# Loading the tail's weights one tile earlier, and moving four waits, in an FFN with adapters

### Which function is being tuned?

```python
# x (8,128,512); W_gate, W_up (1376,512); W_down (512,1376); adapters of rank 16, one of 16 for each batch row
def lora_add(base, inp, A, B):
    Ab, Bb = A[0][lora_indices], B[0][lora_indices]
    t = jnp.einsum('bri,bni->bnr', Ab, inp)
    return base + jnp.einsum('bor,bnr->bno', Bb, t) * 0.5
gate = lora_add(jnp.einsum('bnh,fh->bnf', x, W_gate), x, A_gate, B_gate)
up = lora_add(jnp.einsum('bnh,fh->bnf', x, W_up), x, A_up, B_up)
act = jax.nn.silu(gate) * up
down = lora_add(jnp.einsum('bnf,hf->bnh', act, W_down), act, A_down, B_down)
w = dequantize_int4(weight_q, scale, zero_point, 128)
out = x + jnp.einsum('bsi,oi->bso', down, w) + bias
```

### Which lines change?

Wait for p3_done: the four loads of w_tail and the four gathers of B_down now ask for one sum tile fewer, and wl_raw and wl_lo lie where tile 9's weights were; wl_hi, which lies on tile 10's, is written once tile 10 is done. Both casts of wl_hi and both subtractions for wl_lo stand ahead of the work on td. TensorE's wait for the last unit but one stands at the first matmul that reads it. Weight tile 2 is loaded without a wait; tile 3 waits for the second gather of B, tile 4 for A_down's. One subtraction on VectorE moves from ahead of unit 2 to unit 4. In tile 4, the silu follows the third copy. The load of bias follows those of zs.

```diff
--- before.py
+++ after.py
@@ -122,10 +122,10 @@
         wd_raw = [at(f"wd_raw{n}", p, [P, FM, P], F32) for n, p in enumerate(slots)]
         wd_lo = [at(f"wd_lo{n}", p, [P, FM, P], F32R) for n, p in enumerate(slots)]
         wd_hi = [at(f"wd_hi{n}", p, [P, FM, P], F32R, part) for n, p in enumerate(slots)]
-        zs_in = [at(f"zs_in{n}", p, [P, 2, H], F32, 2 * part) for n, p in enumerate(("xraw", "weights"))]
+        zs_in = [at("zs_in0", "xraw", [P, 2, H], F32, 2 * part), at("zs_in1", "weights", [P, 2, H], F32, 2 * part + 2 * row)]
         bias_t = at("bias_t", "xraw", [P, H], F32, 2 * part + row)
-        wl_raw = at("wl_raw", "weights", [P, PAIRS, H], F32, 4 * row)
-        wl_lo = at("wl_lo", "weights", [P, PAIRS, H], F32R, 4 * row)
+        wl_raw = at("wl_raw", "weights", [P, PAIRS, H], F32, 2 * part)
+        wl_lo = at("wl_lo", "weights", [P, PAIRS, H], F32R, 2 * part)
         wl_hi = at("wl_hi", "weights", [P, PAIRS, H], F32R, 6 * row)
 
         t_stack = at("t_stack", "tstack", [P, 2, NT], F32R)
@@ -284,11 +284,12 @@
             for k in range(KT):
                 load_x(1, k)
             load_w(1)
-            sp.wait_ge(b_landed[0], PAIRS * 16)
             load_w(2)
             sp.wait_ge(w_loed, w_count(0))
+            sp.wait_ge(b_landed[1], PAIRS * 16)
             load_w(3)
             sp.wait_ge(sh_loed, 2)
+            sp.wait_ge(ad_landed, NB * 16)
             load_sum_w(4)
             for j in range(5, 7):
                 sp.wait_ge(w_loed, w_count(j - 3))
@@ -298,12 +299,10 @@
                 load_sum_w(j)
             sp.wait_ge(p3_done, SUM_TILES - 1)
             load_wd(0)
-            sp.wait_ge(p3_done, SUM_TILES)
             for p in range(PAIRS):
                 sp.dma_start(wl_raw[0:TAIL, p, :], w_tail).then_inc(wl_landed, 16)
+            sp.wait_ge(p3_done, SUM_TILES)
             load_wd(1)
-            sp.dma_start(bias_t[:, :], bias.rearrange("(a n) -> a n", a=1).broadcast_to([P, H])
-                         ).then_inc(bias_landed, 16)
 
             def load_zs(k):
                 sp.dma_start(zs_in[k % 2][:, :, :], zs[k:k + 1].broadcast_to([P, 2, H])).then_inc(zs_landed[k % 2], 16)
@@ -312,6 +311,8 @@
             sp.dma_start(wq_int[:, :, :], wq).then_inc(wq_landed, 16)
             load_zs(0)
             load_zs(1)
+            sp.dma_start(bias_t[:, :], bias.rearrange("(a n) -> a n", a=1).broadcast_to([P, H])
+                         ).then_inc(bias_landed, 16)
             sp.wait_ge(down_done, 2)
             load_wd(2)
             for k in range(2, KT):
@@ -366,7 +367,7 @@
             for p in range(PAIRS):
                 gather(b_raw[0:KL, p, MID:FT, :].rearrange("p j m -> p (j m)"), b_late, rows[0:KL, p:p + 1],
                        b_landed[2])
-            pool.wait_ge(p3_done, SUM_TILES)
+            pool.wait_ge(p3_done, SUM_TILES - 1)
             for p in range(PAIRS):
                 gather(wl_raw[KL:P, p, :], b_dn, rows[0:Q, p:p + 1], bd_landed)
 
@@ -549,8 +550,11 @@
                     b_part(j + 2)
                 if j + 1 < FT:
                     sums(j + 1)
-                silu_sum(j, 0)
+                if j > SUMS:
+                    silu_sum(j, 0)
                 third_sum(j)
+                if j == SUMS:
+                    silu_sum(j, 0)
                 if j == FM:
                     wd_part(0)
                 act_sum(j, 0)
@@ -575,9 +579,11 @@
 
             act.wait_ge(wl_landed, PAIRS * 16)
             act.wait_ge(bd_landed, PAIRS * 16)
+            act.wait_ge(p3_done, SUM_TILES)
+            for h in range(2):
+                nc.scalar.copy(wl_hi[:, 2 * h:2 * h + 2, :], wl_raw[:, 2 * h:2 * h + 2, :]).then_inc(wl_hied, 1)
             for h in range(2):
                 td_copy(h)
-                nc.scalar.copy(wl_hi[:, 2 * h:2 * h + 2, :], wl_raw[:, 2 * h:2 * h + 2, :]).then_inc(wl_hied, 1)
                 td_part(h)
             wd_part(1)
             for t in range(KT):
@@ -736,8 +742,6 @@
             w_part(2)
             up_part(1)
             t_part(1)
-            dve.wait_ge(xs_made, 1)
-            nc.vector.tensor_tensor(b22, b22, b11, SUB).then_inc(xs_made, 1)
             b_part(2)
             act_part(0)
             act_part(1)
@@ -761,6 +765,9 @@
                         dve.wait_ge(ad_hied, h + 1)
                         nc.vector.tensor_tensor(ad_st[:, h, :, 1, :, :], of_half(ad_raw, h),
                                                 ad_st[:, h, :, 0, :, :].bitcast(F32), SUB).then_inc(ad_loed, 1)
+                if u == 4:
+                    dve.wait_ge(xs_made, 2)
+                    nc.vector.tensor_tensor(b22, b22, b11, SUB).then_inc(xs_made, 1)
                 if u == 5:
                     dve.wait_ge(xs_made, 3)
                     nc.vector.tensor_tensor(b21, b21, b22, SUB).then_inc(xs_made, 1)
@@ -846,11 +853,12 @@
                                         ).then_inc(dt_loed, 1)
 
             for h in range(2):
-                td_mask(h)
-                td_part(h)
                 dve.wait_ge(wl_hied, h + 1)
                 nc.vector.tensor_tensor(wl_lo[:, 2 * h:2 * h + 2, :], wl_raw[:, 2 * h:2 * h + 2, :],
                                         wl_hi[:, 2 * h:2 * h + 2, :].bitcast(F32), SUB).then_inc(wl_loed, 1)
+            for h in range(2):
+                td_mask(h)
+                td_part(h)
             wd_part(1)
             for t in range(KT):
                 for h in range(2):
@@ -1073,6 +1081,8 @@
                     if n == 2:
                         pe.wait_ge(wd_loed, t + 1)
                     for i in range(FM - (n == 2)):
+                        if (t, h, i) == (0, 0, FM - 1):
+                            pe.wait_ge((act_hied, act_loed)[n], UNITS - 1)
                         mm(ps[:, :], w[s][:, i, :], toks(v, LONG[i], h), start=n + i == 0, stop=False)
                     if n == 1:
                         for u in between:
@@ -1089,8 +1099,6 @@
                 last = mm(ps[:, :], wd_lo[t % 2][:, FM - 1, :], toks(act_hi, LONG[FM - 1], h), start=False, stop=True)
                 last.then_inc(down_done, 1)
 
-            pe.wait_ge(act_hied, UNITS - 1)
-            pe.wait_ge(act_loed, UNITS - 1)
             down_main(0, 0, between=(UNITS - 2, UNITS - 1))
             down_main(0, 1)
             down_tail(0, 0)
```

### What did one profiled run look like?

One profiled execution on the slowest core, in us unless ns is written; L12 is line 12 of the kernel. 1 busy time (PEld: TensorE's weight loads), 2 busy tenths in 40 slices (PEclk: granted clock), 3 DMA queues, 4 the chain that ended last, 5 costly groups with the idle time before them and its releaser, 6 DMA issues.

```text
span 237.7 us, 2905 instructions
## 1 busy us (share of the span) xinstructions
PE 226.0 (95%) x1102; PEld 190.0 (80%) x1102; DVE 138.2 (58%) x202; ACT 101.8 (43%) x153; POOL 57.3 (24%) x54
## 2 busy tenths in 40 slices
PE   8999989999999999999999997975999999999995
PEld 7889967888878888888888886854788888888885
DVE  3978499998887878787875544068230331103222
ACT  5763677895536464646454532084300500000000
POOL 3387778100000000000000005003992000870000
PEclk9999999999999999999999999996799999999999
DMA  6956976900002020202000307930620204501232
GB/s 196 401 158 199 301 223 178 242 20 0 3 0 88 0 88 3 88 0 88 4 0 0 110 0 214 333 141 0 198 92 5 105 0 141 216 0 44 100 122 89
DMA packets 9278, 24.91 MB, mean 105 GB/s; under 512 B 1392, under 2 KB 2288, under 8 KB 9136
## 3 DMA queue, kind: packets, MB, share of 16 engines
q1 hardware_dynamic: 7216, 18.62, 23.3%
q0 software_dynamic: 1616, 5.83, 8.7%
q10 hardware_dynamic: 432, 0.27, 0.4%
HBM read 22.62 MB, written 2.10 MB: 104 GB/s over the span
## 4 chain that ended last, share of the span: by engine, by line
PE 70%; DMA 11%; DVE 7%; ACT 4%; POOL 3%; issue 2%; SPq 2%; ACTq 0%; DVEq 0%
PE gate_ps L1006 13%; PE up_ps L1006 12%; PE up_ps L1076 9%; PE gate_ps L1076 8%; PE up_ps L1111 4%; DMA w_raw<-in_w_gu 3%; DMA wl_raw<-in_b_dn,rows 3%; PE gate_ps L937 3%; PE up_ps L937 3%; PE gate_ps L1111 3%; PE td_ps L1111 2%; DMA x_raw<-in_x_t 2%; POOL b_raw L350 2%; PE gate_ps L1014 2%; PE td_ps L963 2%
## 5 line engine op out<-in xcount | busy, mean ns | idle before, releaser
L350 POOL DMA_INDIRECT wl_raw<-in_b_dn,rows x4 | 3.5, 862 | 101.7 <-PE gate_ps L1014 100.8
L387 POOL TENSOR_TENSOR res<-res,bias_t 128x512 f32<-128x512 f32 x8 | 10.1, 1288 | 22.1 <-DMA res<-in_x 22.1
L845 DVE TENSOR_TENSOR dt_lo<-gate_ps,dt_hi 128x512 fp32r<-128x512 f32 x4 | 2.8, 692 | 20.8 <-ACT dt_hi L574 20.8
L640 DVE SCALAR_TENSOR_TENSOR b_stack<-b_hi,lo_rows,b_raw 96x1024 fp32r<-96x1024 f32 x11 | 14.0, 1276 | 1.1 <-ACT b_hi L423 1.0
L423 ACT CAST b_hi<-b_raw 96x1024 fp32r<-96x1024 f32 x11 | 11.5, 1049 | 6.6 <-DMA b_raw<-in_b_early,rows 4.4
L537 ACT CAST act_hi<-silu 128x512 fp32r<-128x512 f32 x7 | 4.3, 619 | 20.3 <-DVE silu L792 20.3
L1076 PE MATMUL up_ps<-act_hi,wd_hi 128*128 128x512 f32 x40 | 11.4, 438 | 1.4 <-issue 1.4
L574 ACT CAST dt_hi<-gate_ps 128x512 fp32r<-128x512 f32 x4 | 2.3, 587 | 23.1 <-PE gate_ps L1089 23.1
L1076 PEld LDWEIGHTS up_ps<-act_hi,wd_hi 128*128 128x128 f32 x40 | 8.7, 219 | 3.5 <-issue 1.6
L687 DVE TENSOR_TENSOR wd_lo<-wd_raw,wd_hi 128x1280 fp32r<-128x1280 f32 x4 | 6.2, 1554 | 8.0 <-ACT wd_hi L457 8.0
L350 POOL DMA_INDIRECT ad_raw<-in_a_dn,ids x8 | 9.2, 1156 | 2.4 <-issue 2.4
(11 more groups left out here) (255 smaller groups left out, 639.4 us busy)
## 6 DMA issues: line engine op xcount, KB each, us to landing
q_raw<-in_w_sum SPq DMA_DIRECT2D x7, 512.0 KB, 3.3
wd_raw<-in_w_dn SPq DMA_DIRECT2D x4, 640.0 KB, 3.9
x_raw<-in_x_t SPq DMA_DIRECT2D x8, 256.0 KB, 4.2
zs_in<-in_zs SPq DMA_DIRECT2D x4, 512.0 KB, 7.8
res<-in_x SPq DMA_DIRECT2D x8, 256.0 KB, 5.2
out_y<-res SPq DMA_DIRECT2D x7, 256.0 KB, 2.1
w_raw<-in_w_gu SPq DMA_DIRECT2D x3, 512.0 KB, 7.9
wq_int<-in_wq SPq DMA_DIRECT2D x1, 1024.0 KB, 10.0
```

Source lines behind the costliest of these rows:

```text
L350: nc.gpsimd.indirect_dma_start(out=dst, out_offset=None, in_=table, in_offset=bass.IndirectOffsetOnAxis(ap=at_row, axis=0)).then_inc(lande ...
L387: nc.gpsimd.tensor_tensor(res[:, n, :], res[:, n, :], bias_t[:, :], ALU.add).then_inc(biased, 1)
L640: nc.vector.scalar_tensor_tensor(out=b_stack[0:KL, :, j, :], in0=b_hi[0:KL].bitcast(F32), scalar=lo_rows[0:KL, 0:1], in1=b_raw[0:KL, :, j, :],
```

### How long did it take before?

| What | Number |
|---|---|
| median of three runs | 237.58 us |
| the profiled execution's own time, and its span | 239.49 us, 237.7 us |
| busy: PE, DVE, ACT, POOL | 226.0 (95%), 138.2, 101.8, 57.3 us |
| weight tile 2 (L272): sent, cast on ACT | 20.41, 28.34 us |
| VectorE busy from 37.84 to 60.00 us | 21.17 of 22.16 us |
| the subtraction b22 - b11 (L740) | at 35.07 us, 1.23 us |
| wd_raw sent (L278), tile 9 done | 131.05 us |
| last matmul of tile 10; first of down_main | 142.38 us; 144.21 us |
| project_act of tile 10 in down_main(0, 0) | 148.86 to 149.93 us |
| B_down's gathers (L350): issued; last landed | 143.05 to 147.41 us; 154.45 us |
| ScalarE idle before td_a (L564) at 154.52 us, for these gathers | 8.93 us |
| td copy, mask and split of half 0 (ACT and DVE) | 154.52 to 158.89 us |
| wl_hi (L580), wl_lo (L852), each twice | 1.05, 1.23 us each |
| granted clock, 161.40 to 164.34 us | 0.71 |
| granted clock, 164.34 to 166.21 us | 0.50 |
| granted clock, 166.21 to 170.01 us | 0.57 |
| granted clock, 170.01 us to the end | 1.00 |
| the seven matmuls of down_tail at 164.34 us, at 182.04 us | 1.65 + 0.43 us, 0.71 + 0.23 us |

### Did it help?

The kernel now needs 3.1% less time.

The change makes the kernel faster: 230.83 us median (230.68 to 230.94, four runs) where the kernel before took 238.20 us (237.23 to 239.51, four runs), a ratio of 0.9687 with a 95% interval of 0.9634 to 0.974. The gain is 7.4 us against a forecast 10.1, and the time lies above the forecast range. The trace of before is of an execution of 239.49 us, 1.9 us above the median of 237.58 us that the forecast started from. It is one of the slow executions of that kernel, at the same granted clock (0.986) as the others of later runs (0.984 to 0.993). The trace of after is of one of 230.79 us.

A forecast was written before the change was run, and what follows sets the result against it. TensorE, busy 95% of the span, was taken as the bound; 1.4 + 1.7 + 2.9 + 2.6 = 8.6 us plus 1.5 us in the first part gave 10.1 us, hence 227.5 us, range 226.3 to 230.0.

The forecast's parts named there:

- forecast 10.1: Whole kernel: total gain in us, 8.6 around the down projection and its tail plus 1.5 in the first part.
- the waits of 1.7 and 2.9 us: TensorE's waits before the two halves of the first down tail, traced to B_down's gather; both should go.
- the clock stays high: Granted clock near 0.5 after the second tail wait should not recur; its price was 2.6 us in all.
- The wait of 1.4 us before the down projection: TensorE waits there for the last activation unit, which its first matmuls don't read; all 1.4 us should go.
- The adapters' chain: Before the second down tail: starts near 148 us, takes about 8, ends near 156, before TensorE asks at 157 to 158.
- waits of 0.9 and 0.5 us: First part, before L937 and L946: tile 2 sent early no longer holds the first silu; both should go.
- 1.5 us are gained in the first part: Counted from 1.9 us of waits, as VectorE, 96% busy from 38 to 60 us, gets a 1.2 us subtraction.
- The 0.5 us wait for the third copy: First part: copying the third sum ahead of the silu should take away 0.5 us more.

### Why the direction was right and the size wrong

The main cause of the gain is that the tail's weights and B_down's rows land inside the last sum tile. With that part alone in the kernel before, the time was 231.85 us where before took 237.01 and the whole change 230.76. With that part alone taken out of the kernel after, it was 241.87 us, where the kernel after takes 230.8; this is more than the loads bring by themselves, as the other parts of the change cost time when the loads are late.

- **The tail's loads take away the waits of 1.7 and 2.9 us, and the clock stays high: right.** ScalarE's idle time of 8.93 us for the gather is gone, the last gather is in by 139.6 us (143 was forecast), the work on td starts at 146.78 us (148 was forecast), the granted clock is 1.00, and 29 matmuls that took 8.09 us take 6.59 us.
- **The wait of 1.4 us before the down projection goes: right.** The first matmul stands 1.6 us nearer to the start of tile 10 than before.
- **The adapters' chain (the copies, masks and splits of td, the products of the activations with A_down) takes about 8 us and ends near 156 us, before TensorE asks: wrong, it took 11.1 us and ended at 157.9 us.** TensorE asks at 156.8 us and waits 1.3 us at the second tail. The casts of wl now stand ahead of the work on td; GpSimd waits for their low parts and for the int4 weights, both of which are there by 150.3 us (before the change the last low part came at 164.3), so its work on these weights now falls on VectorE's masks. Two masks took 2.84 us instead of 0.76 us. With GpSimd held back until the chain was done, the chain took 8.0 us, the wait was gone and the time was 229.63 us. The forecast's 8 us is what the chain takes with GpSimd idle; it didn't ask what the earlier low parts of wl would set off. The Trainium skill, "SBUF — State Buffer", section "Who interferes with whom", says that a VectorE instruction with two SBUF inputs contends with a GpSimd instruction that reads SBUF, and that one with at most one SBUF input, outside the 2-port perf modes, doesn't. The traces agree: 0.76 against 2.84 us for two masks with both inputs in SBUF, and 0.68 us unchanged for a subtraction that reads PSUM beside GpSimd's cast.
- **Weight tile 2 sent early takes away waits of 0.9 and 0.5 us, and with the third sum's copy ahead of the silu 1.5 us are gained in the first part: wrong, the trace shows 1.1 us, and the early load has a price that the forecast put at nothing.** At the start of tile 10 the trace of after is 1.1 us ahead, and that is less than two traces with the old code differ there (131.02 and 129.12 us). The early load delays the gather of A, which takes 8.3 us instead of 6.8, and TensorE waits 1.0 us for it (1.8 us in a second profile). With the load put back behind the gather of B the time was 229.30 us, 1.5 us less than the kernel after, and the waits did not return. The Trainium skill, "DMA: Bandwidth & Descriptors", section "Issuing engines are not separate DMA queues", says that DMAs started by ScalarE, SyncE or GpSimd run on the same 16 DMA engines and interleave. The traces agree, with 6.5 to 6.9 us for the gather of A in the four traces where the load is sent later and 8.3 to 8.8 us in the four where it is sent at once. The 0.5 us wait for the third copy is gone as forecast.
- **10.1 us, summed from the trace, subtracted from the median: wrong, and the largest part of the miss.** The trace is of an execution of 239.49 us, the median was 237.58 us, and two later sets of seven runs had 237.16 and 237.01 us. The spans fell by 8.7 us, and 239.49 less 8.7 is 230.79 us, which is what the profiled execution of after took. Some of what the trace shows as waits is not in every execution: the kernel with only the tail's loads changed has the old code in the first part, and its profile, of an execution 1.5 us below its own median, had neither the 0.9 nor the 0.5 us wait at tile 2 and cast that tile at 25.8 us instead of 28.3. Which of the waits the median execution of before has is not shown, as only one of its executions was traced.

Together: 227.5 us, plus 1.9 for the starting point, plus 1.3 for the new wait at the second tail, is 230.7 us; 230.83 was measured. What is left, 0.4 us less from the first part and 0.3 us more from the tail than was summed, nearly cancels.

One thing stays open. By the rows, the tail's loads alone should bring 4.6 us of waits and 2.6 us of clock, and from the start of tile 10 on the two traces do differ by 7.3 us; but the medians fell by 5.2 us. The first part varies between executions (the traced one was 230.32 us, the other four 1.1 to 1.8 us longer), but it has the same code in both kernels, and their fastest executions stand only 5.4 us apart (235.73 and 230.32 us). So the tail waits of a median execution of before may be shorter than the traced ones. The last gather of B_down's rows took 7.90 us to land in the trace of before and 6.54 us in the kernel after with these loads put back late, where the load of bias stands further behind. Whether the execution or the place of that load made this difference is not shown.

### What carries over to other kernels?

A load that only gates a side chain can be most of the cost of a stage: look at what the engine at the head of that chain waited for (here ScalarE, 8.93 us for a gather), and find an earlier place in memory for it. When a step is made earlier, list everything that waits on it: the engine that was held back by accident (GpSimd, behind the last wl_lo) may start too, and slow the very chain that was shortened. Before a sum from a trace is subtracted from a median, compare the traced execution's own time with that median, and treat small early waits that hang on a DMA as belonging to that execution until a second one shows them.

### What did the runs show of the hardware?

- Masks of 32x256 elements on VectorE with both inputs in SBUF took 0.42 us each with GpSimd idle and up to 1.51 us beside GpSimd's element work; GpSimd's own subtraction beside them took 1.43 us, and 1.29 us alone. It took 2.43 us in one case, started 0.22 us behind a VectorE subtraction of 128x1280 elements with both inputs in SBUF, which kept the 1.49 us that it takes alone; with GpSimd at work first, that VectorE subtraction took 2.46 us.
- A plain load of 512 KB, sent beside a gather of 512 KB that GpSimd issued, made the gather land 1.4 to 2.3 us later (6.5 to 6.9 us in four traces without the load, 8.3 to 8.8 us in four with it), and holding the load back until that gather was in moved the delay to the next one.
- TensorE's granted clock fell to the 1.2 GHz level around waits of 1.7 and 2.9 us with 1.2 us of work between them (0.71 over the second wait, 0.50 behind it). It also fell in a single wait of 6.3 us (0.76 over the wait, 0.50 behind it). A single wait of 1.3 us at the second tail left it at 1.00.
